# A CIN tower in front of a ranking net: four accumulation chains, three first-layer chunks split into fp32r parts, the half chunk in PSUM, gathers and half of the top net moved ahead

## The chip, the core and the metric

The kernel runs on one core of a Trainium2 chip. The metric is device time in microseconds of one execution, lower is better. The median of three runs of the kernel before is 1762.6 us (1761.63 to 1763.06).

## What is computed

Ids select rows of 32 tables (32 floats each) for 1024 samples; with e[b, h, d] for 32 fields h and 32 dimensions d:

```python
def _cin_forward(inputs, filters):          # twice; 128 outputs each
    x0 = prev = inputs
    for W in filters:
        z = jnp.einsum('bhd,bmd->bhmd', x0, prev).reshape(b, h * m, d)
        cur = jax.nn.relu(jnp.einsum('bpd,pn->bnd', z, W[0]))
        prev = cur; outs.append(cur)
    return jnp.sum(jnp.concatenate(outs, axis=1), axis=-1)
z = _cin_forward(e, (filter_0, filter_1))   # 1024 x 256
h = jnp.concatenate([z, dense_ctx], axis=1)
h = jnp.maximum(h @ W_top1 + b_top1, 0.0)   # 272 x 512
h = jnp.maximum(h @ W_top2 + b_top2, 0.0)   # 512 x 256
y = h @ W_top3
```

The second layer is the bulk: per sample and dimension a 128 x (32 x 128) product, whose 32 parts are then weighted by the 32 fields of x0 and added.

## The kernel before

**Units.** A block is 128 samples (8 blocks). A tile is four dimensions of a block (64 tiles t), 512 columns. A slot is one dimension of a block (256 slots g, four to a tile). A bank is 512 columns of products, that is four fields; a slot has eight banks: four go to ScalarE (A banks, ring of 2), four to VectorE (D banks, ring of 3, D_RING). A step is one A bank and one D bank: 16 steps to a tile. ScalarE's banks are made two slots ahead (A_LEAD = 2).

**First layer.** The symmetric pairs of fields are put into four full chunks and a half one. SP stores a tile of x and copies it six times into x_rep. ScalarE copies one replica to PSUM (place_r, L283). VectorE multiplies it by the others: z1_chunk (L401), 512 columns each, five a tile, at the steps of Z1_AT. TensorE multiplies four chunks as fp32 (l1, L504; an fp32 matmul shows as two instructions) and the half chunk in one fp32r matmul (L508), for which ScalarE writes a rounded copy (half_high, L289) and VectorE the rest on rows 64 to 127 (half_low, L407). Result in bank L1_BANK; relu1 (ScalarE, L295) and p_low (VectorE, L412) take it as a rounded part and a rest, sum1 (VectorE, L421, L424) adds it up for the top net. L1_AT and L1_END place the chunks in steps.

**Second layer.** product (L514 to L516) makes a bank by three fp32r matmuls: hi x lo, hi x hi, lo x hi. for_act and for_dve alternate. ScalarE scales its 16 fields (scale_bank, L303, 128 columns each) into `scaled`, GpSimd adds the 16 to 8 (L230), 4 (L233) and 2 (L238, `fold`). VectorE starts two chains from these two and adds its own 16 fields (multiply_add, L440); the last lands in PSUM, merge (L446) adds the other chain, sum2 (L456, L459) takes the relu and adds it over the dimensions of the block. At block ends TensorE transposes the sum (turn_sum2, L536), ScalarE takes it (L310).

**What sets the order.** Each engine's program is written out in steps: for each step c of a slot an engine does its bank, and then what the step tables name. On VectorE such an operation comes after the third of the four multiply-adds of the bank (q % 4 == 2). Engines wait on counters: TensorE writes D bank n only when VectorE has finished the multiply-adds of bank n - 3:

```python
def for_dve(g, c):
    n = D_BANKS * g + c
    if n >= D_RING:
        pe.wait_ge(mac, H_BANK * (n - D_RING + 1))
```

**Others.** GpSimd gathers the next block's 32 fields (L223) between slots, two a slot for block 1, else one. At the end come 8 outputs of the first top layer (L571 to L573), 4 of the second (L578), 2 of the third (L584), with relus on ScalarE (L345, L350, L354) and one DMA for y.

Of the kernel before, what the change touches and what calls it, by code (L numbers as in the profile page):

```python
# [38 lines left out]
TURNS = 4  # L39
Z1_OPS = SHIFTS + 1  # L40
# [19 lines left out]

def build_dlrm(nc, ctx_t, ids, tables, w_top1, b_top1, w_top2, b_top2, w_top3, filt0, filt0_t, mask0, filt1, ident, out):
    es = ExitStack()
    with es:
# [118 lines left out]
        def _(sp):  # L182
# [34 lines left out]
            sp.dma_start(out.rearrange("b o -> o b"), y[:]).then_inc(y_out, 16)  # L217
# [3 lines left out]
        def _(pool):  # L221
# [5 lines left out]
            def fold_products(g):  # L227
# [405 lines left out]
```

## Time and profile before

| | |
|---|---|
| median of the runs | 1762.6 us |
| profiled execution, its time | 1763.09 us |
| its span (first to last instruction) | 1761.3 us |
| TensorE matmuls busy | 1690.2 us (96%) |
| VectorE busy | 1551.7 us (88%) |
| GpSimd busy | 1393.8 us (79%) |
| ScalarE busy | 1270.4 us (72%) |
| mean granted TensorE clock | 0.998 of full |

The span lacks 1.8 us of what a run's time counts, and the profiled execution is 0.5 us above the median. PE is TensorE's matmuls, PEld its weight loads, DVE VectorE, ACT ScalarE, POOL GpSimd, SP the queue of DMAs. L514 is line 514 of the kernel. An engine's share of busy time averages over the tile; who bounds is read from the waits and from the distances of starts.

### The profile page before, as it was taken

What the parts mean: (1) busy time and instruction counts of PE and PEld (TensorE: products, weight loads), DVE (VectorE), ACT (ScalarE), POOL (GpSimd) and SP (SyncE); (2) the same over time, 40 slices, a digit from 0 to 9 for tenths busy, and PEclk for the clock granted to TensorE, in tenths of its full rate; (3) what the DMA queues carried; (4) which work ended last, traced back from release to release, by engine and by line L of the source; (5) the groups of instructions that cost most, each with busy time, mean ns of one, the idle gap of its engine ahead of it and who ended that gap; (6) DMA issues with size and microseconds to landing.
All of it is one profiled execution on the core that took longest, in us unless ns stands there. A gap on an engine that the chain in (4) does not pass through costs nothing.

```text
span 1761.3 us, 27261 instructions
## 1 busy us (share of the span) xinstructions
PE 1690.2 (96%) x6808; PEld 1278.6 (73%) x6808; DVE 1551.7 (88%) x5159; ACT 1270.4 (72%) x4315; POOL 1393.8 (79%) x1044
## 2 busy tenths in 40 slices
PE   0699999999999999999999999999999999999998
PEld 0376777777777777777777777777777777777773
DVE  0688999999999999999999999999999999999981
ACT  1477777777777777777777777777777777777772
POOL 7399988888888888888888888888888867766770
PEclk9999999999999999999999999999999999999999
DMA  4422221221222222122122212212221221222000
GB/s 112 160 64 64 82 62 61 81 78 46 81 81 62 61 81 80 44 81 81 60 63 81 78 46 81 81 58 65 82 78 45 81 79 54 64 79 75 2 1 1
DMA packets 84369, 119.47 MB, mean 68 GB/s; under 512 B 13201, under 2 KB 34321, under 8 KB 84082
## 3 DMA queue, kind: packets, MB, share of 16 engines
q1 hardware_dynamic: 75586, 112.73, 19.9%
q0 software_dynamic: 8192, 4.21, 1.7%
q8 instruction: 54, 0.88, 0.2%
q14 instruction: 105, 0.86, 0.2%
q10 hardware_dynamic: 432, 0.79, 0.1%
HBM read 109.29 MB, written 8.39 MB: 67 GB/s over the span
## 4 chain that ended last, share of the span: by engine, by line
PE 88%; POOL 8%; issue 2%; DVE 1%; DMA 1%; ACT 0%; ACTq 0%; POOLq 0%; SPq 0%; DVEq 0%
PE ps L516 25%; PE ps L515 25%; PE ps L514 25%; PE ps L504 12%; POOL emb L223 3%; POOL scaled L230 2%; POOL scaled L233 1%; PE ps L508 1%; PE ps L578 1%; POOL fold L238 1%; DVE acc L440 1%; PE ps L572 0%; PE ps L573 0%; DMA x_rep<-x_by_field 0%; ACT scaled L303 0%
## 5 line engine op out<-in xcount | busy, mean ns | idle before, releaser
L303 ACT ACTIVATE scaled<-ps,emb 128x128 f32<-128x128 f32 x4096 | 1171.0, 372 | 393.4 <-PE ps L516 388.1
L440 DVE SCALAR_TENSOR_TENSOR acc<-ps,emb,acc 128x128 f32<-128x128 f32 x3328 | 964.0, 343 | 57.1 <-PE ps L516 42.8
L514 PE MATMUL ps<-w_lo,p_hi 128*128 128x512 f32 x2048 | 904.4, 442 | 7.0 <-DVE acc L440 3.5
L516 PE MATMUL ps<-w_hi,p_lo 128*128 128x512 f32 x2048 | 804.7, 393 | 0.0
L515 PE MATMUL ps<-w_hi,p_hi 128*128 128x512 f32 x2048 | 803.0, 392 | 0.0
L230 POOL TENSOR_TENSOR scaled<-scaled 128x1024 f32<-128x1024 f32 x256 | 614.0, 2399 | 234.0 <-ACT scaled L303 232.8
L514 PEld LDWEIGHTS ps<-w_lo,p_hi 128*128 128x128 f32 x2048 | 385.7, 188 | 152.3 <-issue 61.8
L515 PEld LDWEIGHTS ps<-w_hi,p_hi 128*128 128x128 f32 x2048 | 385.1, 188 | 134.3 <-issue 59.7
L516 PEld LDWEIGHTS ps<-w_hi,p_lo 128*128 128x128 f32 x2048 | 384.6, 188 | 83.5
L233 POOL TENSOR_TENSOR scaled<-scaled 128x512 f32<-128x512 f32 x256 | 333.2, 1302 | 20.1
L504 PE MATMUL ps<-z,w_in 128*128 128x512 f32 x512 | 263.0, 597 | 58.3 <-DVE z L401 58.3
L223 POOL DMA_INDIRECT emb<-table,ids_sb x256 | 248.0, 969 | 48.7 <-issue 19.1
L401 DVE TENSOR_TENSOR z<-ps,x_rep 128x512 f32<-128x512 f32 x320 | 217.2, 681 | 4.0 <-ACT ps L283 4.0
L238 POOL TENSOR_TENSOR fold<-scaled 128x256 f32<-128x256 f32 x256 | 189.0, 738 | 20.1
L440 DVE SCALAR_TENSOR_TENSOR acc<-ps,emb,fold 128x128 f32<-128x128 f32 x512 | 155.2, 345 | 52.5 <-PE ps L516 41.7
L504 PEld LDWEIGHTS ps<-z,w_in 128*128 128x128 f32 x512 | 97.4, 191 | 82.7 <-issue 61.0
L440 DVE SCALAR_TENSOR_TENSOR ps<-ps,emb,acc 128x128 f32<-128x128 f32 x256 | 88.7, 347 | 0.0
L446 DVE TENSOR_TENSOR ps<-ps,acc 128x128 f32<-128x128 f32 x256 | 74.1, 289 | 0.0
L459 DVE SCALAR_TENSOR_TENSOR sum_rows<-ps,sum_rows 128x128 f32<-128x128 f32 x248 | 69.6, 281 | 0.0
L283 ACT ACTIVATE ps<-x_rep 128x512 f32<-128x512 f32 x64 | 39.6, 619 | 36.5 <-DMA x_rep<-x_by_field 36.5
L407 DVE TENSOR_TENSOR half_hl<-z,half_hl 64x512 fp32r<-64x512 f32 x64 | 47.8, 747 | 11.1 <-ACT half_hl L289 3.1
L412 DVE SCALAR_TENSOR_TENSOR p_lo<-ps,p_hi 128x512 fp32r<-128x512 f32 x64 | 43.6, 681 | 3.3 <-ACT p_hi L295 3.3
(42 smaller groups left out, 284.4 us busy)
## 6 DMA issues: line engine op xcount, KB each, us to landing
x_rep<-x_by_field SPq DMA_DIRECT2D x381, 256.0 KB, 3.8
x_by_field<-x_t SPq DMA_DIRECT2D x128, 64.0 KB
emb<-table,ids_sb POOLq DMA_INDIRECT x256, 2.4
scaled<-filt SPq DMA_DIRECT2D x1, 2048.0 KB, 12.1
t_w<-w_top SPq DMA_DIRECT2D x2, 512.0 KB
x_rep<-x_by_field ACTq DMA_DIRECT2D x3, 256.0 KB, 4.8
w_in<-filt SPq DMA_DIRECT2D x1, 384.0 KB, 3.5
w_in<-filt_t SPq DMA_DIRECT2D x1, 384.0 KB, 3.7
```

The source lines that it names most:

```text
L223: nc.gpsimd.indirect_dma_start(emb[:, k % 3, f, :], None, tables[f], bass.IndirectOffsetOnAxis(ids_sb[:, k, f:f + 1].bitcast(U32), 0)).the ...
L230: nc.gpsimd.tensor_tensor(scaled[:, s, 0:8, :], scaled[:, s, 0:8, :], scaled[:, s, 8:16, :], ALU.add).then_inc(halved, 1)
L233: nc.gpsimd.tensor_tensor(scaled[:, s, 0:4, :], scaled[:, s, 0:4, :], scaled[:, s, 4:8, :], ALU.add).then_inc(halved, 1)
L238: nc.gpsimd.tensor_tensor(fold[:, s, :, :], scaled[:, s, 0:2, :], scaled[:, s, 2:4, :], ALU.add).then_inc(folded, 1)
L303: one = nc.scalar.activation(scaled[:, g % 3, H_BANK * c + j, :], ps[:, A_AT + n % A_RING, j * N2:(j + 1) * N2], ACT.Copy, scale=field_sca ...
L401: nc.vector.tensor_tensor(z1[:, n, :].rearrange("p (d g r) -> p g d r", d=D_TILE, g=GROUPS), by_group(ps[:, R_BANK, :]), by_group(x_rep[:, ...
L440: nc.vector.scalar_tensor_tensor(to, ps[:, D_AT + n % D_RING, j * N2:(j + 1) * N2], field_scalar(g, H_BANK * (A_BANKS + c) + j), before, A ...
L446: nc.vector.tensor_tensor(chains_end(g), chains_end(g), acc[:, g % 2, 0, :], ALU.add).then_inc(merged, 1)
L504: nc.tensor.matmul(ps[:, L1_BANK, :], w0_in[:, 0, n, :], z1[:, n, :], start=(n == 0), stop=False).then_inc(l1_chunks, 1)
L514: nc.tensor.matmul(to, p_hi[:, t % 2, cols], w1_lo[:, c, :], start=True, stop=False)
L515: nc.tensor.matmul(to, p_hi[:, t % 2, cols], w1_hi[:, c, :], start=False, stop=False)
L516: return nc.tensor.matmul(to, p_lo[:, t % 2, cols], w1_hi[:, c, :], start=False, stop=True)
```

## The change

Constants: CHAINS = 4, SPLIT = 3, SPLIT_FROM = 2, EARLY = 22. GpSimd stops at four sums a slot (two additions, not three). VectorE runs four chains; the ends of three go to `ends`, that of the fourth to PSUM, and once a tile three merges of 512 columns and one 512-column sum2 take the place of four merges and four sums of 128; GpSimd folds the sum at block ends. From tile 2 on chunks 0 to 2 are split into a rounded part (ScalarE, z1_high) and a rest (GpSimd, z1_low), and TensorE multiplies each in three fp32r matmuls. The half chunk's product is written to PSUM by VectorE (half_chunk), comes first, and half_high and half_low read it there. 22 gathers of block 1 are issued before slot 0. The first top layer for samples 0 to 511 starts in the last two slots, its banks are others, and the second half follows the first one's second layer. The steps at which everything happens are new.

```diff
+EARLY = 22
...
+CHAINS = 4
+SPLIT = 3
+SPLIT_FROM = 2
...
-L1_AT = {10: 0, 12: 1, 14: 2}
-L1_END = {0: 3, 2: 4}
+L1_AT = {12: 4, 14: 0, 15: 3}
+L1_END = {0: 1, 2: 2}
+L1_ORDER = (4, 0, 3, 1, 2)
+L1_ORDER_0 = (0, 3, 1, 2)
 P_AT, SUM1_AT = 4, 5
-Z1_AT = {0: 0, 2: 1, 8: 2, 10: 3, 12: 4}
-HALF_AT, R_AT, RELU_AT = 14, 15, 3
-TURN_AT = 7
-SUM2_AT = 8
+HALF_AT, HALF_LOW_AT = 6, 9
+Z1_AT = {7: 0, 8: 1, 10: 2, 11: 3}
+Z1_ORDER = (0, 1, 2, 3)
+RELU_AT = 3
+R_AT, HALF_HIGH_AT = 2, 8
+HI_AT = {9: 0, 10: 1, 12: 2}
+LOW_AFTER = {0: 3, 1: 3, 2: 4}
+TURN_AT = 13
+SUM2_AT, SUM2_TAKEN_AT = 15, 1
+FOLD2_AFTER = 1
...
+        def half_product(t):
+            return ps[:, T_BANK if t < 2 else L1_BANK, :]
...
-                pool.wait_ge(halved, 2 * g + 1)
-                nc.gpsimd.tensor_tensor(scaled[:, s, 0:4, :], scaled[:, s, 0:4, :], scaled[:, s, 4:8, :],
...
+                pool.wait_ge(halved, g + 1)
                 if g >= 3:
-                    pool.wait_ge(mac, MACS * (g - 3) + 2)
-                nc.gpsimd.tensor_tensor(fold[:, s, :, :], scaled[:, s, 0:2, :], scaled[:, s, 2:4, :],
+                    pool.wait_ge(mac, MACS * (g - 3) + CHAINS)
+                nc.gpsimd.tensor_tensor(fold[:, s, :, :], scaled[:, s, 0:4, :], scaled[:, s, 4:8, :],
                                         ALU.add).then_inc(folded, 1)
+
+            def z1_low(t, n):
+                pool.wait_ge(z1_hi_ready, SPLIT * (t - SPLIT_FROM) + n + 1)
+                nc.gpsimd.tensor_tensor(z1_lo[:, n, :], z1[:, n, :], z1_hi[:, n, :].bitcast(F32),
+                                        ALU.subtract).then_inc(z1_lo_ready, 1)
...
             for f in range(FIELDS):
                 gather(0, f)
+            for f in range(EARLY):
+                gather(1, f)
             for g in range(SLOTS):
                 fold_products(g)
...
                 if g < BLOCK_SLOTS // 2:
...
+                    if EARLY + g < FIELDS:
+                        gather(1, EARLY + g)
...
+                nc.scalar.activation(z1_hi[:, n, :], z1[:, n, :], ACT.Copy).then_inc(z1_hi_ready, 1)
...
+                act.wait_ge(half_ready, t + 1)
...
+                nc.scalar.activation(half_hl[:], half_product(t), ACT.Copy).then_inc(half_hi, 1)
...
+                    if step in HI_AT and t + 2 < TILES:
+                        z1_high(t + 2, HI_AT[step])
+                    if step == R_AT and 0 < t < TILES - 2:
+                        place_r(t + 2)
...
+            def half_chunk(t):
...
+                nc.vector.tensor_tensor(half_product(t).rearrange("p (d g r) -> p g d r", d=D_TILE, g=GROUPS),
+                                        by_group(ps[:, R_BANK, :]), by_group(x_rep[:, t % 2, 1 + SHIFTS, :]),
+                                        ALU.mult).then_inc(half_ready, 1)
...
-                nc.vector.tensor_tensor(half_hl[64:P, :], z1[64:P, SHIFTS, :], half_hl[64:P, :].bitcast(F32),
+                nc.vector.tensor_tensor(half_hl[64:P, :], half_product(t)[64:P, :], half_hl[64:P, :].bitcast(F32),
                                         ALU.subtract).then_inc(half_lo, 1)
...
-                c, j, chain = q // H_BANK, q % H_BANK, q % 2
...
-                if q < 2:
+                if q < CHAINS:
                     dve.wait_ge(folded, g + 1)
+                    if g:
+                        dve.wait_ge(mac, MACS * g + q - CHAINS + 1)
                     before = fold[:, g % 3, q, :]
                 else:
...
+                to = acc[:, chain, :]
+                if q >= MACS - CHAINS and g >= D_TILE and g % D_TILE == 0:
+                    if q < MACS - 1:
+                        dve.wait_ge(merged, (CHAINS - 1) * (g // D_TILE))
+                    else:
+                        dve.wait_ge(summed, g // D_TILE)
+                if q == MACS - 1:
+                    to = ps[:, T_BANK, (g % D_TILE) * P:(g % D_TILE + 1) * P]
+                elif q >= MACS - CHAINS:
+                    to = ends[:, chain, g % D_TILE, :]
                 nc.vector.scalar_tensor_tensor(to, ps[:, D_AT + n % D_RING, j * N2:(j + 1) * N2],
...
+            def merge(t, n):
...
+                nc.vector.tensor_tensor(ps[:, T_BANK, :], ps[:, T_BANK, :], ends[:, n, :, :].rearrange("p s n -> p (s n)"),
                                         ALU.add).then_inc(merged, 1)
...
+            def sum2(t):
+                k = block_of(t)
+                wide = sum2_wide[:, k % 2, :]
...
-                    nc.vector.tensor_scalar(rows, chains_end(g), 0.0, None, ALU.max).then_inc(summed, 1)
...
             for t in range(2):
-                for n in range(Z1_OPS):
-                    z1_chunk(t, n)
-                half_low(t)
+                half_chunk(t)
+                for n in range(SHIFTS):
+                    z1_chunk(t, L1_ORDER_0[n])
+                    if n == 0:
+                        half_low(t)
...
+                    if t and step < CHAINS - 1:
+                        merge(t - 1, step)
+                    if t and step == CHAINS - 1:
+                        sum2(t - 1)
...
                     if step == HALF_AT and t + 2 < TILES:
+                        half_chunk(t + 2)
+                    if step == HALF_LOW_AT and t + 2 < TILES:
                         half_low(t + 2)
...
+                if n == SHIFTS:
+                    pe.wait_ge(half_lo, t + 1)
+                    last = nc.tensor.matmul(ps[:, L1_BANK, :], w0_lhh[:], half_hl[:], start=at == 0, stop=at == SHIFTS)
+                elif n < SPLIT and t >= SPLIT_FROM:
+                    pe.wait_ge(z1_hi_ready, SPLIT * (t - SPLIT_FROM) + n + 1)
+                    nc.tensor.matmul(ps[:, L1_BANK, :], w0_lo[:, n, :], z1_hi[:, n, :], start=at == 0, stop=False)
+                    nc.tensor.matmul(ps[:, L1_BANK, :], w0_hi[:, n, :], z1_hi[:, n, :], start=False, stop=False)
+                    pe.wait_ge(z1_lo_ready, SPLIT * (t - SPLIT_FROM) + n + 1)
+                    last = nc.tensor.matmul(ps[:, L1_BANK, :], w0_hi[:, n, :], z1_lo[:, n, :],
+                                            start=False, stop=at == SHIFTS)
...
+                    if g >= SLOTS - A_LEAD and c == 3:
+                        t1(0, g - (SLOTS - A_LEAD))
+            t1(0, 2)
+            t1(0, 3)
+            pe.wait_ge(t_act, 3)
             turn_sum2(BLOCKS - 1)
...
+            def t2(half):
+                pe.wait_ge(t_act, 4 if half == 0 else 10)
...
+            pe.wait_ge(merged, (CHAINS - 1) * TILES)
+            t2(0)
+            for o in range(4):
+                t1(1, o)
+            t2(1)
+            t3(0)
+            t3(1)
```

## Rows read from the trace of the kernel before

**Rows 1.** The page: the chain that ended last, and one of the costliest groups.

```profile
PE 88%; POOL 8%; issue 2%; DVE 1%; DMA 1%; ACT 0%; ACTq 0%; POOLq 0%; SPq 0%; DVEq 0%
...
L233 POOL TENSOR_TENSOR scaled<-scaled 128x512 f32<-128x512 f32 x256 | 333.2, 1302 | 20.1
```

**Rows 2.** Waits, 200 to 1690 us: us in total, times, longest.

```profile
ACT scaled L303 <- PE ps L516: 350.5, 754, 1.1
...
PEld ps L514 <- issue: 55.4, 232, 0.2
```

**Rows 3.** Timeline of TensorE: start, length, line, tiles, count [idle before].

```profile
801.08 1.02 PE L504 MATMUL ps<-z,w_in 128*128 128x512 f32 x2
...
802.18 0.40 PE L515 MATMUL ps<-w_hi,p_hi 128*128 128x512 f32 x1
...
808.34 0.40 PE L508 MATMUL ps<-half_hl,w_lhh 128*128 128x512 f32 x1
...
834.03 0.40 PE L508 MATMUL ps<-half_hl,w_lhh 128*128 128x512 f32 x1
```

**Rows 4.** Timeline of VectorE in the same tile.

```profile
814.35 0.68 DVE L424 SCALAR_TENSOR_TENSOR sum_wide<-ps,sum_wide 128x512 f32<-128x512 f32 x1
814.95 2.15 DVE L440 SCALAR_TENSOR_TENSOR acc<-ps,emb,acc 128x128 f32<-128x128 f32 x8
...
817.59 0.31 DVE L440 SCALAR_TENSOR_TENSOR ps<-ps,emb,acc 128x128 f32<-128x128 f32 x1
817.82 0.59 DVE L440 SCALAR_TENSOR_TENSOR acc<-ps,emb,fold 128x128 f32<-128x128 f32 x2
818.33 0.28 DVE L446 TENSOR_TENSOR ps<-ps,acc 128x128 f32<-128x128 f32 x1
```

**Rows 5.** Timeline around half_low: in an early tile (ScalarE, VectorE), then a later one.

```profile
127.34 0.65 ACT L289 ACTIVATE half_hl<-z 128x512 fp32r<-128x512 f32 x1
...
128.19 1.38 DVE L440 SCALAR_TENSOR_TENSOR acc<-ps,emb,acc 128x128 f32<-128x128 f32 x5
129.60 1.29 DVE L407 TENSOR_TENSOR half_hl<-z,half_hl 64x512 fp32r<-64x512 f32 x1
...
802.29 0.69 DVE L407 TENSOR_TENSOR half_hl<-z,half_hl 64x512 fp32r<-64x512 f32 x1
803.01 0.35 DVE L440 SCALAR_TENSOR_TENSOR acc<-ps,emb,acc 128x128 f32<-128x128 f32 x1
```

**Rows 6.** Timeline of VectorE and TensorE in the last slots: a bank handed back.

```profile
1713.08 0.60 DVE L440 SCALAR_TENSOR_TENSOR acc<-ps,emb,acc 128x128 f32<-128x128 f32 x2
...
1713.73 0.50 PE L514 MATMUL ps<-w_lo,p_hi 128*128 128x512 f32 x1 [0.26 <-DVE acc L440]
```

**Rows 7.** Timeline of GpSimd and of TensorE's half chunk in the first tiles.

```profile
42.72 0.94 POOL L223 DMA_INDIRECT emb<-table,ids_sb  x1 [0.31 <-issue]
71.43 2.37 POOL L230 TENSOR_TENSOR scaled<-scaled 128x1024 f32<-128x1024 f32 x1 [27.77 <-ACT scaled L303]
...
78.68 2.41 POOL L230 TENSOR_TENSOR scaled<-scaled 128x1024 f32<-128x1024 f32 x1
...
82.36 0.40 PE L508 MATMUL ps<-half_hl,w_lhh 128*128 128x512 f32 x1
...
217.10 0.40 PE L508 MATMUL ps<-half_hl,w_lhh 128*128 128x512 f32 x1
```

**Rows 8.** Timeline of the end, then windows: busy PE, PEld, DVE, ACT, POOL, clock, DMA.

```profile
1721.16 0.35 DVE L440 SCALAR_TENSOR_TENSOR ps<-ps,emb,acc 128x128 f32<-128x128 f32 x1
...
1723.18 0.76 PE L571 MATMUL ps<-ctx_hhl,wc_lhh 96*128 96x512 f32 x1 [0.46 <-ACT sums L310]
...
1729.46 0.80 PE L571 MATMUL ps<-ctx_hhl,wc_lhh 96*128 96x512 f32 x1
...
1735.31 0.80 PE L571 MATMUL ps<-ctx_hhl,wc_lhh 96*128 96x512 f32 x1
...
1700.00:1730.00 30.00, 25.58 (x86) 16.60 (x85) 20.62 (x79) 11.00 (x38) 14.56 (x12) 0.89 0.00 0
```

More of the change, by code:

```diff
@@ L252, in _ @@
                 gather(0, f)
+            for f in range(EARLY):
+                gather(1, f)
             for g in range(SLOTS):
                 fold_products(g)
+                for n, after in LOW_AFTER.items():
+                    t, dd = (g - after) // D_TILE, (g - after) % D_TILE
+                    if dd == 0 and SPLIT_FROM <= t + 2 < TILES:
+                        z1_low(t + 2, n)
                 if g < BLOCK_SLOTS // 2:
-                    for f in (2 * g, 2 * g + 1):
-                        gather(1, f)
+                    if EARLY + g < FIELDS:
+                        gather(1, EARLY + g)
                 else:
@@ L267, in _ @@
                     fold_sum1(g // BLOCK_SLOTS)
+                if g % BLOCK_SLOTS == FOLD2_AFTER and g > BLOCK_SLOTS:
+                    fold_sum2(g // BLOCK_SLOTS - 1)
+            fold_sum2(BLOCKS - 1)
         @block.scalar
@@ new lines, in _, with relu_t1, relu_t2 @@
+                    if step == R_AT and 0 < t < TILES - 2:
+                        place_r(t + 2)
+            def relu_t1(half, o):
+                act.wait_ge(t_mm, 6 * half + o + 1)
+                nc.scalar.activation(hidden[half][:, o * COLS:(o + 1) * COLS], ps[:, TOP1_BANKS[o % len(TOP1_BANKS)], :],
+                                     ACT.Relu, bias=bias1[:, o:o + 1]).then_inc(t_act, 1)
+            def relu_t2(half):
+                for o in range(2):
+                    act.wait_ge(t_mm, 6 * half + 4 + o + 1)
+                    nc.scalar.activation(hidden2[half][:, o, :], ps[:, TOP2_BANKS[o], :],
+                                         ACT.Relu, bias=bias2[:, o:o + 1]).then_inc(t_act, 1)
@@ L352, in _ @@
+            act.wait_ge(small_in, 16 * 5)
+            for o in range(4):
+                relu_t1(0, o)
+            take_sum2(BLOCKS - 1)
+            relu_t2(0)
+            for o in range(4):
+                relu_t1(1, o)
+            relu_t2(1)
             for half in range(2):
                 act.wait_ge(t_mm, 12 + half + 1)
-                nc.scalar.activation(y[0:1, half * COLS:(half + 1) * COLS], ps[0:1, 4 + half, :],
+                nc.scalar.activation(y[0:1, half * COLS:(half + 1) * COLS], ps[0:1, Y_BANKS[half], :],
@@ L427, in multiply_add @@
             def multiply_add(g, q):
-                c, j, chain = q // H_BANK, q % H_BANK, q % 2
+                c, j, chain = q // H_BANK, q % H_BANK, q % CHAINS
                 n = D_BANKS * g + c
@@ L472, in _ @@
                     multiply_add(g, q)
-                    if g and q == 1:
-                        merge(g - 1)
-                    if g and q == 3:
-                        sum2(g - 1)
                     if q % H_BANK != 2:
@@ L489, in _ @@
                         turn_x(block_of(t) + 1, t % T_BLOCK - (T_BLOCK - TURNS))
-            merge(SLOTS - 1)
-            sum2(SLOTS - 1)
+            for n in range(CHAINS - 1):
+                merge(TILES - 1, n)
+            sum2(TILES - 1)
         @block.tensor
@@ L579, in _, with t3 @@
                                                 hidden[half][:, k * COLS:(k + 1) * COLS], start=(k == 0), stop=(k == 3))
                     last.then_inc(t_mm, 1)
-            for half in range(2):
-                pe.wait_ge(t_act, 8 + 2 * (half + 1))
+            def t3(half):
+                if half:
+                    pe.wait_ge(t_act, 12)
                 for k in range(2):
-                    last = nc.tensor.matmul(ps[0:1, 4 + half, :], w3[:, k:k + 1], hidden2[half][:, k, :],
+                    last = nc.tensor.matmul(ps[0:1, Y_BANKS[half], :], w3[:, k:k + 1], hidden2[half][:, k, :],
```

189 lines of the change are left out of this document (103 added, 86 removed).

## The prediction, made blind

> **What bounds the kernel now.** I read the page first: TensorE is busy 96% of the span and carries 88% of the chain that ended last [rows 1]. Then the waits between 200 and 1690 us: ScalarE alone waits 350 us for TensorE's products, and TensorE appears there only with the "issue" gaps of its weight loads, behind nobody else's work [rows 2]. So in the steady part every tile takes what TensorE needs. The matmuls of the half chunk (L508) come 834.03 - 808.34 = 25.69 us apart [rows 3], which is the period of one tile (16 steps). An fp32 chunk (L504) costs what it adds to the distance of the matmuls around it: 802.18 - 801.08 = 1.10 us, less one ordinary distance of 0.23, so 0.87 us [rows 3]. The 96 product matmuls and L508 share the rest: (25.69 - 4 x 0.87) / 97 = 0.229 us each. A step is two products of three matmuls, 1.374 us.
>
> **TensorE's side of the change.** From tile 2 on three of four fp32 chunks become three fp32r matmuls each: 3 x (0.870 - 3 x 0.229) = 0.55 us less, so TensorE alone would need 25.14 us a tile. Two bounds for a split matmul: 0.229 (the product form, same shape and type) and 0.87/2 (half an fp32 chunk); I take the first, since the form is the same.
>
> **VectorE's side.** I price each operation by the distance from its start to the next start, while nothing is waited for. A multiply-add takes 0.2585: eight in 2.15 us, the last of them 0.34 long, (2.15 - 0.34) / 7 [rows 4]. A 512-column operation that reads PSUM takes 0.60 (814.35 to 814.95), a 128-column merge, 0.28 long, by the same overlap of 0.085 some 0.20, and the old sum the same [rows 4]. half_low is dearer: at 129.60 ScalarE's half had long been there (127.34 + 0.65), and yet it began only 0.03 after the multiply-add before it had ended (128.19 + 1.38 = 129.57), where an ordinary successor would have begun 0.085 before that end: 0.11 lost ahead of it [rows 5]. Behind it the next began 0.72 after its start (802.29 to 803.01), not 0.60: 0.12 lost [rows 5].
> Per tile the change removes four merges and four sums (8 x 0.20 = 1.6) and adds three 512-column merges and one 512-column sum (4 x 0.60 = 2.4): +0.8. The first two multiply-adds of a slot (q0, q1) already depend on nothing of each other and take 0.51 for both (817.82 to 818.33), so four chains instead of two make one no cheaper; the bound from below is the 0.23 that one took behind a transpose (817.59 to 817.82) [rows 4]. In total VectorE's work stays under 25.14, so a share of busy time would say that all is well. What matters is where it lies.
>
> **The dense run.** After the change every step from 0 to 11 has exactly one 512-column operation: merges in 0 to 2, sum2 in 3, p_low 4, sum1 5, half_chunk 6, z1 7 and 8, half_low 9, z1 10 and 11. Such a step takes VectorE 4 x 0.2585 + 0.60 = 1.63 us, against TensorE's 1.374 in steps 1 and 3 to 11 (0 and 2 hold a split chunk, 2.06). Through step 2 VectorE still catches up; from step 3 on it falls behind by 0.26 a step. TensorE may be three banks ahead (D_RING): three steps, 4.12, less 0.9 for the product and its hand-over, 1.63 for the bank and 0.13 for its end leave a lag of 1.5 us, used up by about step 9. Before the change the large operations stood two or more steps apart nearly everywhere, and the lag never reached it [rows 2]. From then TensorE stops at the bank, and what it loses it can't win back.
> The period is then the loop "TensorE writes bank 3, VectorE runs through banks 3 to 11, TensorE goes on with bank 14, up to bank 3 of the next tile":
> - the product of bank 3 and the hand-over to VectorE: 0.85 + 0.05 (taken as long as the one from VectorE to TensorE, below)
> - bank 3: 1.63, and 0.13 more because its last multiply-add waits for sum2 to be written (0.68 + 0.05 instead of 0.60): 1.76
> - banks 4 to 8, 10, 11: 7 x 1.63 = 11.42
> - bank 9 with half_low: 1.63 + 0.11 + 0.12 = 1.87
> - the end of the last multiply-add after its slot, 0.085, hand-over to TensorE 0.05 (1713.08 + 0.60 to 1713.73), and the first matmul after a wait, 0.50 long instead of 0.39: 0.11 [rows 6]
> - steps 14, 15, 0, 1, 2 of TensorE: 5 x 1.374 + 3 x 0.687 (split chunks) + 0.870 = 9.80
> Sum: 25.99 us a tile, against 25.69 now. The split gives 0.55 and the dense run takes 0.85. Ending the loop at bank 9 or 10 gives a shorter period (about 25.7), at bank 12 a shorter one still, so bank 11 decides.
>
> **half_low.** Its half now comes from PSUM, not SBUF. Its nearest row is the operation itself, 0.11 + 0.12 above an ordinary one, and I keep that; the other bound is the 0.60 of every other operation that reads PSUM. The row can't say which of its two peculiarities costs it: two SBUF inputs, which the change removes, or rows from partition 64 on, which stay. The Trainium skill, page "VectorE: DVE Perf Modes", section "Two Vector instructions with no wait between them", says that an instruction whose input or output begins in another quadrant of partitions than the last one's starts only when all earlier ones have finished. By that rule the price stays and a tile takes 25.99; were it the two SBUF inputs, 25.75. No run here separates them yet.
>
> **The other engines.** GpSimd loses the 256-column addition (0.74) in each slot and gains three z1_low a tile. It hasn't done this subtraction before; the nearest row is its 512-column addition, 1.30 [rows 1], the upper bound the 1024-column one, 2.4 [rows 7]. 4 x (2.48 + 1.37 + 0.98) + 3 x 1.38 = 23.5 us, below 25.99: hidden. ScalarE gains three copies of about 0.55 a tile; it now waits 350 us of 1490 for TensorE [rows 2], 6 us a tile, so they are hidden; the ring of two banks tolerates the 0.2 to 0.4 by which steps 8 to 10 outrun it. half_chunk costs 0.60 as the z chunk did. x_rep is free and turned as late as now, give or take two steps of 30 us of lead.
>
> **Start.** In the first tiles GpSimd is the bound: with two gathers a slot it needs 78.68 - 71.43 = 7.25 us for the first slot, 29 a tile at that rate [rows 7]. From 82.36 to 217.10 five tiles take 134.74 instead of 128.45: 6.3 us lost [rows 7]. The 22 early gathers follow at 1.25 each (0.94 + 0.31) from 43.7 on and end about 71.2, just when GpSimd gets its first products (71.43) [rows 7]; later slots have at most one gather. Gain 6.3. Against it: the first matmul now waits for half_low instead of z, about 1.4 later, of which TensorE's later work makes up some; and the gathers share GpSimd and the DMA with the first replicas. I take 1.0 (0 to 3).
>
> **End.** The last multiply-add ends at 1721.51, the span at 1761.3, and all between is serial [rows 8]. Now 1.67 us pass up to the first top matmul (1723.18), and the first half's four outputs take 1729.46 - 1723.18 = 6.28 for two and 2 x 1.95 (5.85 for three) for the others: 10.2. The first two are slow because TensorE stood idle before them and runs at 1.2 GHz for a while: the granted clock of 1700 to 1730 is 0.89 [rows 8]. After the change these four lie beside VectorE's last work and the tail of it, which grows: three dependent merges and a sum at 0.68 + 0.03, GpSimd's two additions 1.35, the transpose 0.5: 4.7 us. New is that t2(1) waits for the relu right before it, 0.95. Gain 1.67 + 10.2 - 4.7 - 0.95 = 6.2; if the clock falls as now, 2.4 less. t1(0, 0) sits in slot 254, where VectorE bounds: about 0.5, as much as those slots give elsewhere.
>
> **Sum** against the profiled execution (span 1761.3, time 1763.1; the median is 0.5 less): 62 tiles x 0.30 = +18.6, start of the loop -6.3, first matmul +1.0, end -6.2: +7.1. That is 1770.2, and 1769.7 for the median.
>
> **Rivals.** (1) half_low becomes ordinary: 62 x 0.24 = 15 less, 1755, faster. For it: the two SBUF inputs go, and GpSimd held it up through them in the early tiles (it took 1.29 at 129.60 [rows 5]). Against: it still begins at partition 64. (2) Not slower but far faster: multiply-adds get cheaper in four chains. The run must lose 0.85 over 36 of them, so from 0.235 a piece on TensorE is the bound again: 25.14 a tile, 1769.7 - 62 x 0.85 = 1717. For it: the 0.23 at 817.59 [rows 4]. Against: the independent pair at 817.82. (3) GpSimd's z1_low is as dear as the 1024-column addition: above 2.1 us a piece GpSimd is the bound; at 2.4 it needs 26.8 a tile, +50, 1820; part of that, with a collision of ScalarE's copies, gives 1780 to 1800.
>
> **Chances.** A tile of 25.99 (own range 1761 to 1776, as hand-overs and the multiply-add are uncertain by a few ns): 0.54. Rival 1: 0.15. Rival 2: 0.15. Rival 3 and its like: 0.16. A measurement tells about 0.2% from nothing, 3.5 us. Faster: 0.15 + 0.12 + 0.03 = 0.30; within: 0.17 + 0.03 = 0.20; slower: 0.50. The range leaves out rival 2 and the far part of rival 3: 1748 to 1788.
>
> **What would show it.** Distance of the half chunk's matmuls 25.99 (25.75, 25.14); the products' first matmul waiting for VectorE's multiply-add several times in each tile, at steps 9 to 14; VectorE without a gap from step 3 to 11 and idle from 12 to 15; start distances 0.2585 and 0.72; no waits of VectorE for fold; the chain that ended last more than half VectorE. A period at 25.14 would make the dense run wrong.

## The result: 1781.2 us, 1.1% slower

The kernel after takes 1781.16 us (median of 4 runs, 1780.89 to 1782.34) against 1762.66 us (4 runs, 1761.63 to 1763.06): a ratio of 1.0107, 95% interval 1.009 to 1.0125. It is slower, as forecast, by 18.5 us where 7.1 were forecast. The profiled execution spans 1780.5 us, before 1761.3, so 19.2 us are to be explained. Where no range stands with a time of an experiment, it is of one run.

First the page of the kernel after: busy time, the chain that ended last, and groups of section 5.

```profile
PE 1699.6 (95%) x6994; PEld 1289.8 (72%) x6994; DVE 1584.5 (89%) x4904; ACT 1349.5 (76%) x4502; POOL 1447.7 (81%) x990
...
PE 54%; DVE 31%; issue 11%; POOL 2%; DMA 1%; ACT 1%; DVEq 0%; ACTq 0%; SPq 0%; POOLq 0%
...
L267 POOL TENSOR_TENSOR z_lo<-z,z_hi 128x512 fp32r<-128x512 f32 x186 | 237.5, 1292 | 0.0
```

Against [rows 1] the chain tells the story: it was 88% TensorE, now VectorE carries 31% of it (a sign given in advance was more than half; the part on the prediction comes back to it). The share of busy time hardly tells it (VectorE 88% before, 89% now).

Next the waits of the kernel after between 200 and 1690 us: us in total, times, longest. They answer to [rows 2].

```profile
ACT scaled L360 <- PE ps L624: 275.1, 509, 1.2
...
PEld ps L622 <- DVE acc L531: 68.1, 173, 0.7
...
PEld ps L622 <- DVE ps L531: 24.9, 61, 0.4
```

The weight loads of TensorE's products (PEld) now wait for multiply-adds: 68.1 + 24.9 us in 57 tiles, some four times a tile. No row of that kind was there before. The matmuls themselves lose less: 26.17 us a tile here against the 25.05 that TensorE needs when it waits for nobody (experiment 8), 1.12. ScalarE's copies (z1_high) wait 0.4 us a tile for VectorE (22.6 us, 57 times), as z1_chunk is late too.

Now one tile on TensorE in the kernel after, which answers to [rows 3]: the half chunk (L604), and the first matmul of a VectorE bank (L622) where it had to wait, 0.50 long instead of 0.40.

```profile
779.62 0.40 PE L604 MATMUL ps<-half_hl,w_lhh 128*128 128x512 f32 x1
...
804.98 0.50 PE L622 MATMUL ps<-w_lo,p_hi 128*128 128x512 f32 x1 [0.23 <-DVE acc L531]
...
805.78 0.39 PE L604 MATMUL ps<-half_hl,w_lhh 128*128 128x512 f32 x1
...
808.25 0.50 PE L622 MATMUL ps<-w_lo,p_hi 128*128 128x512 f32 x1
...
818.66 0.39 PE L624 MATMUL ps<-w_hi,p_lo 128*128 128x512 f32 x1
```

The half chunks are 805.78 - 779.62 = 26.16 us apart; the median over all tiles is 26.17. The last stop of a tile is at 808.25, in bank 14. The matmul at 818.66 is the last of bank 3's product. VectorE over the same place in the kernel after, which answers to [rows 4] and [rows 5]:

```profile
802.96 0.86 DVE L531 SCALAR_TENSOR_TENSOR acc<-ps,emb,acc 128x128 f32<-128x128 f32 x3
803.85 0.69 DVE L487 TENSOR_TENSOR half_hl<-ps,half_hl 64x512 fp32r<-64x512 f32 x1
804.57 1.13 DVE L531 SCALAR_TENSOR_TENSOR acc<-ps,emb,acc 128x128 f32<-128x128 f32 x4
...
807.84 0.35 DVE L531 SCALAR_TENSOR_TENSOR ps<-ps,emb,acc 128x128 f32<-128x128 f32 x1
808.10 1.12 DVE L531 SCALAR_TENSOR_TENSOR acc<-ps,emb,fold 128x128 f32<-128x128 f32 x4
809.13 2.15 DVE L531 SCALAR_TENSOR_TENSOR acc<-ps,emb,acc 128x128 f32<-128x128 f32 x8
...
813.58 0.87 DVE L531 SCALAR_TENSOR_TENSOR acc<-ps,emb,fold 128x128 f32<-128x128 f32 x3 [1.10 <-PE ps L624]
...
818.65 0.34 DVE L531 SCALAR_TENSOR_TENSOR acc<-ps,emb,acc 128x128 f32<-128x128 f32 x1
819.09 0.87 DVE L531 SCALAR_TENSOR_TENSOR ends<-ps,emb,acc 128x128 f32<-128x128 f32 x3
819.87 0.68 DVE L553 SCALAR_TENSOR_TENSOR sum_wide<-ps,sum_wide 128x512 f32<-128x512 f32 x1
820.67 0.36 DVE L531 SCALAR_TENSOR_TENSOR ps<-ps,emb,acc 128x128 f32<-128x128 f32 x1
820.94 0.86 DVE L531 SCALAR_TENSOR_TENSOR acc<-ps,emb,fold 128x128 f32<-128x128 f32 x3
```

Here is the forecast loop. Step 11's last multiply-add starts at 807.84, ends at 808.19, and 0.06 later TensorE starts bank 14. VectorE idles 1.10 us before 813.58 (step 0) and less in step 1, and waits once more before bank 3: it is done at 818.99 (818.65 + 0.34) and starts at 819.09, 0.04 after the product's last matmul has ended (818.66 + 0.39). From there it runs without a wait for TensorE to the end of the next step 11. Eight multiply-adds take 2.15 us, as in [rows 4]: four chains make them no cheaper. half_low begins 0.03 after the end of the three ahead of it (802.96 + 0.86 = 803.82), and the next one 0.72 after it, as in [rows 5].

### The profile page after: what moved, and what is told of

Its sections match the earlier page's. It is cut to its first block, busy times and chain, and to the rows that moved or that the text cites. A ratio compares the mean times of both kernels' runs of the same rounds, so it can differ in the third digit from the quotient of the medians.

```text
span 1780.5 us, 28609 instructions
## 1 busy us (share of the span) xinstructions
PE 1699.6 (95%) x6994; PEld 1289.8 (72%) x6994; DVE 1584.5 (89%) x4904; ACT 1349.5 (76%) x4502; POOL 1447.7 (81%) x990
## 4 chain that ended last, share of the span: by engine, by line
PE 54%; DVE 31%; issue 11%; POOL 2%; DMA 1%; ACT 1%; DVEq 0%; ACTq 0%; SPq 0%; POOLq 0%
DVE acc L531 15%; PE ps L622 15%; PE ps L624 13%; PE ps L623 13%; DVE ends L531 4%; PE ps L614 4%; DVE z L469 3%; PE ps L608 2%; PE ps L610 2%; PE ps L607 2%; DVE ps L531 2%; DVE p_lo L492 2%; DVE sum_wide L553 2%; DVE sum_wide L504 2%; POOL emb L250 2%
## 5 line engine op out<-in xcount | busy, mean ns | idle before, releaser
L622 PE MATMUL ps<-w_lo,p_hi 128*128 128x512 f32 x2048 | 850.0, 415 | 17.0 <-DVE acc L531 13.7
L531 DVE SCALAR_TENSOR_TENSOR acc<-ps,emb,acc 128x128 f32<-128x128 f32 x2048 | 583.8, 341 | 25.7 <-PE ps L624 23.7
L622 PEld LDWEIGHTS ps<-w_lo,p_hi 128*128 128x128 f32 x2048 | 384.0, 188 | 199.7 <-DVE acc L531 74.5
L531 DVE SCALAR_TENSOR_TENSOR acc<-ps,emb,fold 128x128 f32<-128x128 f32 x1024 | 301.8, 341 | 63.7 <-PE ps L624 63.5
L262 POOL TENSOR_TENSOR fold<-scaled 128x512 f32<-128x512 f32 x256 | 331.5, 1295 | 20.1
L267 POOL TENSOR_TENSOR z_lo<-z,z_hi 128x512 fp32r<-128x512 f32 x186 | 237.5, 1292 | 0.0
L531 DVE SCALAR_TENSOR_TENSOR ends<-ps,emb,acc 128x128 f32<-128x128 f32 x768 | 220.6, 342 | 10.2 <-PE ps L624 1.8
L340 ACT ACTIVATE z_hi<-z 128x512 fp32r<-128x512 f32 x186 | 126.6, 681 | 24.3 <-DVE z L469 24.2
L540 DVE TENSOR_TENSOR ps<-ps,ends 128x512 f32<-128x512 f32 x192 | 132.1, 688 | 0.2
L604 PE MATMUL ps<-half_hl,w_lhh 128*128 128x512 f32 x64 | 25.7, 402 | 60.1 <-DVE half_hl L487 60.1
L608 PE MATMUL ps<-z_hi,w_hi 128*128 128x512 f32 x186 | 73.7, 396 | 0.0
L610 PE MATMUL ps<-z_lo,w_hi 128*128 128x512 f32 x186 | 73.4, 394 | 0.0
L614 PE MATMUL ps<-z,w_in 128*128 128x512 f32 x140 | 73.2, 611 | 0.0
```

Source lines behind the costliest of these rows:

```text
L262: nc.gpsimd.tensor_tensor(fold[:, s, :, :], scaled[:, s, 0:4, :], scaled[:, s, 4:8, :], ALU.add).then_inc(folded, 1)
L267: nc.gpsimd.tensor_tensor(z1_lo[:, n, :], z1[:, n, :], z1_hi[:, n, :].bitcast(F32), ALU.subtract).then_inc(z1_lo_ready, 1)
L531: nc.vector.scalar_tensor_tensor(to, ps[:, D_AT + n % D_RING, j * N2:(j + 1) * N2], field_scalar(g, H_BANK * (A_BANKS + c) + j), before, A ...
L540: nc.vector.tensor_tensor(ps[:, T_BANK, :], ps[:, T_BANK, :], ends[:, n, :, :].rearrange("p s n -> p (s n)"), ALU.add).then_inc(merged, 1)
L614: last = nc.tensor.matmul(ps[:, L1_BANK, :], w0_in[:, 0, n, :], z1[:, n, :], start=at == 0, stop=at == SHIFTS)
L622: nc.tensor.matmul(to, p_hi[:, t % 2, cols], w1_lo[:, c, :], start=True, stop=False)
```

## The experiments

The period given with each is the median distance of the half chunk's matmuls.

**1. Merges cut to 32 columns** (so the layer's sum lacks most of three chains).

```diff
-                nc.vector.tensor_tensor(ps[:, T_BANK, :], ps[:, T_BANK, :], ends[:, n, :, :].rearrange("p s n -> p (s n)"),
+                nc.vector.tensor_tensor(ps[:, T_BANK, 0:32], ps[:, T_BANK, 0:32], ends[:, n, 0, 0:32],
```

> The changed kernel with its three merges a tile cut to 32 of 512 columns (the other columns stay unmerged, so the output is not the reference's). They lie in steps 0 to 2, before the dense run of steps 3 to 11. VectorE's work falls by about 3 x 0.5 = 1.5 us a tile. Theory of the dense run (the loop leaves bank 3 and comes back to it; steps 0 to 2 are TensorE's): the distance of the half chunk's matmuls stays at 26.17 us, within 0.05. Rival, VectorE's total work bounds the tile: 24.7 to 25.2 us, 60 us off the span.

1781.3 us, period 26.17: 1.5 us less of VectorE's work in a tile changes nothing. Its timeline shows where the time went: the merges take 0.10 instead of 0.60, and the multiply-adds behind them wait for TensorE.

```profile
813.77 0.19 DVE L540 TENSOR_TENSOR ps<-ps,ends 128x32 f32<-128x32 f32 x1
813.87 0.34 DVE L531 SCALAR_TENSOR_TENSOR acc<-ps,emb,fold 128x128 f32<-128x128 f32 x1
815.05 0.87 DVE L531 SCALAR_TENSOR_TENSOR acc<-ps,emb,acc 128x128 f32<-128x128 f32 x3 [0.84 <-PE ps L624]
```

**2. sum1 (step 5) cut to 32 columns** (so the first layer's sum is left out for the rest).

```diff
-                    nc.vector.scalar_tensor_tensor(wide, ps[:, L1_BANK, :], 0.0, wide, ALU.max,
+                    nc.vector.scalar_tensor_tensor(wide[:, 0:32], ps[:, L1_BANK, 0:32], 0.0, wide[:, 0:32], ALU.max,
```

> The changed kernel with sum1 (step 5, inside the dense run) cut to 32 of 512 columns in seven tiles of eight (output not the reference's). VectorE's work falls by 0.5 us, a third of what the merges' cut takes away. Dense run: the period falls by that, 26.17 to about 25.67, some 27 us off the span. Rival, total work: the same 0.5; rival, the split matmuls or another engine bound: no change. With the merges' run beside it only the dense run gives 0 there and 0.5 here.

1754.2 us, 27 less, period 25.68. Two views of this kernel, VectorE and TensorE:

```profile
810.31 0.18 DVE L504 SCALAR_TENSOR_TENSOR sum_wide<-ps,sum_wide 128x32 f32<-128x32 f32 x1
810.41 1.12 DVE L531 SCALAR_TENSOR_TENSOR acc<-ps,emb,acc 128x128 f32<-128x128 f32 x4
```

```profile
792.66 0.40 PE L604 MATMUL ps<-half_hl,w_lhh 128*128 128x512 f32 x1
...
818.38 0.39 PE L604 MATMUL ps<-half_hl,w_lhh 128*128 128x512 f32 x1
```

The two half chunks shown are 25.72 apart, the median of all is 25.68. One operation 0.50 shorter (0.10 to the next start instead of 0.60) takes 0.49 from the period, in full. Three such, in steps 0 to 2, took nothing. The sum of VectorE's work can't explain this pair; the place in the tile does.

**3. No chunk split.**

```diff
-SPLIT_FROM = 2
+SPLIT_FROM = 64
...
-                    if step in HI_AT and t + 2 < TILES:
+                    if step in HI_AT and SPLIT_FROM <= t + 2 < TILES:
```

> The changed kernel without the split: chunks 0 to 2 stay fp32, so ScalarE's three copies and GpSimd's three subtractions a tile are gone too. All three chunks lie in steps 14, 0 and 2, in TensorE's stretch of the loop. Dense run: the period grows by 3 x 0.18 = 0.55, to 26.7 us (span about 1780.5 + 33 = 1814). Rival, GpSimd's or ScalarE's new work is what slows the tile: 25.7 us or less. Rival, VectorE alone bounds: no change, since VectorE's work is the same.

1812.9 us, period 26.67: the split gives 0.50 a tile, though TensorE's stops for VectorE stay. That bears out the loop: the split chunks lie in steps 14, 0 and 2, its TensorE part. ScalarE's copies and GpSimd's subtractions are gone here too, and the run is slower, not faster: their work isn't what bounds the tile.

**4. Only places moved.** Three z1 chunks and the transposition of x on VectorE come two steps later, and ScalarE's and GpSimd's parts with them. Steps 8 and 11 then hold no extra.

```diff
-Z1_AT = {7: 0, 8: 1, 10: 2, 11: 3}
+Z1_AT = {7: 0, 10: 1, 12: 2, 13: 3}
...
-HI_AT = {9: 0, 10: 1, 12: 2}
-LOW_AFTER = {0: 3, 1: 3, 2: 4}
-TURN_AT = 13
+HI_AT = {9: 0, 12: 1, 14: 2}
+LOW_AFTER = {0: 3, 1: 4, 2: 4}
+TURN_AT = 15
```

> The changed kernel with nothing but places moved: z1 chunk 1 from step 8 to 10, chunk 2 from 10 to 12, chunk 3 from 11 to 13, the transpose from 13 to 15, ScalarE's and GpSimd's halves of the chunks one or two steps later with them. The same work on every engine. Dense run: steps 8, 11 are free, the lag stays below what the ring of three tolerates, TensorE bounds again: 25.2 us a tile, 62 x 0.97 = 60 less, 1721 us, faster than both. If VectorE's, GpSimd's or ScalarE's amount of work were the cause: no change, 1781. Against the dense run, in part: GpSimd gets the chunks later and may be late with a fold at block ends, up to 5 us in all.

1728.15 us (1727.87 to 1728.94), ratio to the kernel before 0.9803 (0.9787 to 0.9819), period 25.29. The same operations in other steps are 53 us faster. Its run is 7 us above what was expected, and 0.24 us a tile above experiment 8's 25.05: stops that are left. Weight loads behind multiply-adds, 200 to 1690 us:

```profile
PEld ps L622 <- DVE acc L531: 27.5, 119, 0.5
```

**5. half_low on all rows** of the kernel after (rows 0 to 63 of its operand get the rest too, which isn't what is to be computed).

```diff
-                nc.vector.tensor_tensor(half_hl[64:P, :], half_product(t)[64:P, :], half_hl[64:P, :].bitcast(F32),
+                nc.vector.tensor_tensor(half_hl[:], half_product(t), half_hl[:].bitcast(F32),
```

> The changed kernel with half_low on all 128 rows instead of rows 64 to 127 (rows 0 to 63 of its operand then hold the rest too, so the output isn't the reference's). Theory: the price comes from beginning at another row than the neighbours. Then 0.11 ahead of it and 0.12 behind it go, and, since step 9 lies in the dense run, the period falls from 26.17 to 25.94 us, the run from 1781 to about 1767. Rival: the price belongs to the operation (a subtraction, rounded output): period 26.17, 1781.

1766.6 us, period 25.91. VectorE in this kernel:

```profile
796.17 0.86 DVE L531 SCALAR_TENSOR_TENSOR acc<-ps,emb,acc 128x128 f32<-128x128 f32 x3
796.94 0.68 DVE L487 TENSOR_TENSOR half_hl<-ps,half_hl 128x512 fp32r<-128x512 f32 x1
797.54 1.12 DVE L531 SCALAR_TENSOR_TENSOR acc<-ps,emb,acc 128x128 f32<-128x128 f32 x4
```

It begins 0.77 after the three ahead of it, and the next 0.60 later: an ordinary operation, though it handles twice the rows. The edit changes the first row and the number of rows together. Another place of the kernel after separates the two, an operation on 64 rows that begins at row 0:

```profile
19.14 0.56 DVE L431 TENSOR_TENSOR w_lo<-w_in,w_hi 128x384 fp32r<-128x384 f32 x1 [10.81 <-ACT w_hi L322]
19.62 0.34 DVE L434 SCALAR_TENSOR_TENSOR w_lhh<-w_lhh,mask,w_in 64x128 fp32r<-64x128 f32 x1
```

It begins 0.08 before the end of the one ahead of it (19.70), as an ordinary successor does. So the price is that of starting at row 64. That agrees with the Trainium skill, page "VectorE: DVE Perf Modes", section "Two Vector instructions with no wait between them": a start in another quadrant waits for all earlier operations. Here that costs 0.11 ahead and 0.12 behind, and 0.26 in the period.

**6. sum2 two multiply-adds earlier,** so that the last one of step 3 finds it written.

```diff
+                    if t and step == CHAINS - 1 and q % H_BANK == 0:
+                        sum2(t - 1)
                     if q % H_BANK != 2:
                         continue
...
-                    if t and step == CHAINS - 1:
-                        sum2(t - 1)
```

> The changed kernel, sum2 emitted two multiply-adds earlier (behind the first of step 3), so that the last multiply-add finds it written and doesn't wait; nothing else moved. Theory (the run of steps 3 to 11 sets the period, and what the wait costs in it is paid each tile): 0.19 to 0.20 less a tile, period 25.98, about 1769. Rival (the 0.18 a tile above the forecast lie elsewhere, in hand-overs between VectorE and TensorE): period 26.1 or more, 1778 or more.

1767.7 us, period 25.97, as expected. VectorE in this kernel:

```profile
812.44 0.68 DVE L553 SCALAR_TENSOR_TENSOR sum_wide<-ps,sum_wide 128x512 f32<-128x512 f32 x1
813.03 0.60 DVE L531 SCALAR_TENSOR_TENSOR ends<-ps,emb,acc 128x128 f32<-128x128 f32 x2
```

Nothing waits behind sum2 any more: 0.59 to the next start instead of 0.80. It is VectorE's wait for a result of its own, and it was in the period with its full 0.20.

**7. Without the early gathers** (two a slot in the first 16 slots).

```diff
-            for f in range(EARLY):
-                gather(1, f)
...
-                    if EARLY + g < FIELDS:
-                        gather(1, EARLY + g)
+                    for f in (2 * g, 2 * g + 1):
+                        gather(1, f)
```

> The changed kernel without the 22 early gathers: two a slot in the first 16 slots, as before the change. Theory: the first tile periods grow to 28 or 29 us again, the steady period stays 26.17, and the run takes 1781 + 4 to 6 = 1785 to 1787. The gain is a little smaller here than the 6.3 us of the kernel before, because a tile takes longer anyway and hides some. Rival (the early gathers only shifted the wait to the start): 1781.

1786.0 us, 4.8 more. The fourth to sixth periods are 27.3, 28.4 and 27.7 instead of 26.2 (4.9 more in all); all later ones are the same.

**8. Spread, half_low on all rows, sum2 early,** together: the edits of experiments 4 and 6, and the one shown. half_low here multiplies ScalarE's half by a column of 0 (rows 0 to 63) and -1 (64 to 127), which two operations fill at the start, so all is computed.

```diff
-                nc.vector.tensor_tensor(half_hl[64:P, :], half_product(t)[64:P, :], half_hl[64:P, :].bitcast(F32),
-                                        ALU.subtract).then_inc(half_lo, 1)
+                nc.vector.scalar_tensor_tensor(half_hl[:], half_hl[:].bitcast(F32), low_rows[:], half_product(t),
+                                               ALU.mult, ALU.add).then_inc(half_lo, 1)
```

> The kernel with the places spread (28 to 31 us shorter runs came from that alone: 1728.2), and in addition half_low on all 128 rows through a column that is 0 for rows 0 to 63 and -1 for the others (the output is the reference's again), and sum2 behind the first multiply-add of step 3. Theory: VectorE's three longest steps get shorter by 0.12 to 0.23 each, what is left of TensorE's waits behind VectorE (26 us) mostly goes, period 25.14 to 25.20, 1719 to 1722. Rival: TensorE's own matmuls set the 25.29 us of that kernel already (its split chunks cost more than three product matmuls): 1728.

(The "28 to 31" in it is a slip: 1781.2 - 1728.2 is 53.) 1712.3 us (1711.87 to 1713.04), ratio to before 0.9711 (0.9695 to 0.9728), 7 to 10 below what was expected. TensorE's half chunks, and one wait row, 200 to 1690 us:

```profile
775.42 0.39 PE L610 MATMUL ps<-half_hl,w_lhh 128*128 128x512 f32 x1
...
800.46 0.39 PE L610 MATMUL ps<-half_hl,w_lhh 128*128 128x512 f32 x1
```

```profile
PEld ps L628 <- DVE acc L537: 0.8, 2, 0.5
```

Here 25.05 us is what TensorE needs by itself; the blind figure of 25.14 was 0.09 too high. In steps without first-layer work the products come 0.227 apart (median), not 0.229.

**9. The kernel before, with early gathers only.**

```diff
+            for f in range(22):
+                gather(1, f)
...
-                    for f in (2 * g, 2 * g + 1):
-                        gather(1, f)
+                    if 22 + g < FIELDS:
+                        gather(1, 22 + g)
```

> The kernel before the change with one thing added: 22 gathers of block 1 ahead of slot 0, and one a slot for the other ten. Theory (the first tiles were bound by GpSimd and lost 6.3 us there): the tiles between the second and the eighth half chunk all take 25.7, and the run 1762.7 - 6.3 = 1756.4. Rival (the early gathers shift GpSimd's first work and the first matmul as much): 1760 to 1763.

1756.3 us (1755.2 to 1757.4), ratio 0.9964 (0.9952 to 0.9977), 7.2 below the kernel before in the same comparison (1763.5). From the second on the early periods are 25.69. This part of the change is worth what was said (6.3), alone.

**10. Kernel 8 with no chunk split.**

```diff
-SPLIT_FROM = 2
+SPLIT_FROM = 64
```

ScalarE's copies (z1_high) are still made here, though nothing reads them.

> The last kernel (1712.3 us, 25.05 a tile) with no chunk split: SPLIT_FROM is 64. There TensorE waits for nobody in a tile, so what the split is worth shows by itself. Forecast from the blind terms: 3 x (0.870 - 3 x 0.229) = 0.55 a tile: period 25.60, run 1712.3 + 62 x 0.55 = 1746. Rival (a split chunk costs more than three product matmuls, or its waits do): 25.4 to 25.5.

1743.0 us, period 25.55. TensorE in this kernel:

```profile
787.50 0.40 PE L610 MATMUL ps<-half_hl,w_lhh 128*128 128x512 f32 x1
...
813.05 0.39 PE L610 MATMUL ps<-half_hl,w_lhh 128*128 128x512 f32 x1
```

The split of three chunks is worth 25.55 - 25.05 = 0.50 (0.55 forecast), the same 0.50 as in experiment 3. Without any split this kernel still needs 0.14 less a tile than the kernel before (25.69), whose ordinary matmuls follow each other at 0.229 to 0.230 on average, where these do at 0.228. That was in no term of the forecast, and what causes it wasn't tried.

**11. Kernel 8 with the fourth chunk split too.**

```diff
-SPLIT = 3
+SPLIT = 4
...
-L1_AT = {12: 4, 14: 0, 15: 3}
-L1_END = {0: 1, 2: 2}
-L1_ORDER = (4, 0, 3, 1, 2)
+L1_AT = {12: 4, 14: 0}
+L1_END = {0: 1, 1: 2, 2: 3}
+L1_ORDER = (4, 0, 1, 2, 3)
...
-HI_AT = {9: 0, 12: 1, 14: 2}
-LOW_AFTER = {0: 3, 1: 4, 2: 4}
+HI_AT = {9: 0, 12: 1, 14: 2, 15: 3}
+LOW_AFTER = {0: 3, 1: 4, 2: 4, 3: 5}
```

> The 1712.3 us kernel with the fourth full chunk split too (SPLIT = 4, first-layer order 4, 0, 1, 2, 3 at steps 12, 14, 0, 1, 2). TensorE needs 0.870 - 0.687 = 0.18 less a tile: 24.87, and 62 x 0.18 = 11 less: 1701. GpSimd gets another 1.25 us a tile, and it waited 2.2 us a tile for ScalarE; VectorE waited 0.8. Rival: one of the two, or ScalarE's copy at step 15, becomes late, and the period stays 25.0 to 25.3: 1710 to 1728.

1805.1 us (1803.14 to 1810.67), ratio 1.0248 (1.0228 to 1.0268), period 26.54, worse than either bound of mine. TensorE, then GpSimd, in this kernel:

```profile
807.80 0.50 PE L616 MATMUL ps<-z_lo,w_hi 128*128 128x512 f32 x1 [1.39 <-POOL z_lo L269]
```

```profile
799.08 2.56 POOL L269 TENSOR_TENSOR z_lo<-z,z_hi 128x512 fp32r<-128x512 f32 x2
801.78 0.96 POOL L252 DMA_INDIRECT emb<-table,ids_sb  x1
802.75 2.40 POOL L259 TENSOR_TENSOR scaled<-scaled 128x1024 f32<-128x1024 f32 x1
805.23 1.29 POOL L264 TENSOR_TENSOR fold<-scaled 128x512 f32<-128x512 f32 x1
806.48 1.26 POOL L269 TENSOR_TENSOR z_lo<-z,z_hi 128x512 fp32r<-128x512 f32 x1
```

The third matmul of the new chunk stands in the middle of TensorE's program and waits for the 1.26 us at 806.48, which stands behind a gather and a slot's two additions on GpSimd. The gather counts: GpSimd issues its last one at 1467.06, and from then on the periods of the same kernel are 24.89 (median of the last ten).

**12. The same with that subtraction one slot earlier.**

```diff
-LOW_AFTER = {0: 3, 1: 4, 2: 4, 3: 5}
+LOW_AFTER = {0: 3, 1: 4, 2: 4, 3: 4}
```

> The kernel with four split chunks (1805.1 us), GpSimd's subtraction for the fourth one slot earlier: LOW_AFTER 4 instead of 5 for it. In the 1805 us kernel TensorE stood for that result once a tile (1.39 us at 807.80), while its input had been there since 801.45 and GpSimd did a gather and two sums first (801.78 to 806.5). Theory: place alone was the fault, GpSimd's total fits: 24.87 a tile, 1701. Rival: GpSimd's total is too much beside 24.87 (its operations and gathers are about 24.5 there), and VectorE waits for fold or TensorE for the rest instead: 25.0 to 25.4, 1710 to 1735.

1704.8 us (1704.69 to 1704.83), ratio to before 0.967 (0.9654 to 0.9687), the fastest of all. TensorE in this kernel, 24.86 apart (median 24.87):

```profile
771.08 0.39 PE L610 MATMUL ps<-half_hl,w_lhh 128*128 128x512 f32 x1
...
795.94 0.39 PE L610 MATMUL ps<-half_hl,w_lhh 128*128 128x512 f32 x1
```

GpSimd's total was not the trouble in an ordinary tile. What is above 1701 lies at the block ends: at six of seven a tile takes 25.6 to 25.8, 0.7 to 0.9 above the others, where kernel 8 shows 0.1. There TensorE stops for the rest of a split chunk, of chunk 1 this time (six times, 0.31 to 0.50 us, first at 303.61), and GpSimd, 11% of the chain in this kernel, has the additions of the block's sums to do as well. The seventh block end, behind the last gather, costs only 0.15. That GpSimd's load causes these stops fits, but no edit tested it.

## Why the prediction was right, and what was mis-sized

**Direction and mechanism: right.** TensorE stopped at VectorE's bank, the dense run decided, and what VectorE needed outside it was free. Experiments 1 and 2 show it with nearly equal edits in different steps, experiment 4 with no work taken away at all.

**Two signs failed.** VectorE was to be idle from step 12 to 15; it was still behind there and idled in steps 0 and 1. And it was to be more than half of the chain that ended last, which shows 31%. The chain of the tile shown goes over to TensorE at 804.98. At 808.25 it doesn't return to VectorE, since the stop there is only 0.15 us longer than the usual distance (the matmul ahead of it starts at 807.87). By the loop VectorE has 15.27 of 26.17 us (the last two rows of the table below), more than half; the view counts it otherwise, and the sign was badly chosen.

**The size was off.** The run got 18.5 us slower, not 7.1. The loop sum was 25.99 us, measured are 26.17. The time 1781.2 lies in the range given, but 5 us outside the likeliest case's own range (1761 to 1776): the range covers it only by the part kept for the third rival, which did not come. That is luck, not foresight. By terms, from the rows of the kernel after:

| term | forecast | measured | from |
|---|---|---|---|
| hand-over to bank 14, first matmul's extra, TensorE's steps 14 to 2, product and hand-over of bank 3 | 10.86 | 10.90 | 819.09 - 808.19 |
| bank 3 with sum2 | 1.76 | 1.85 | 820.94 - 819.09 |
| banks 4 to 11 | 13.38 | 13.42 | rest of 26.17 |

The term that was mis-sized most is "bank 3: 1.63, and 0.13 more because its last multiply-add waits for sum2 to be written": the distance is 820.67 - 819.87 = 0.80 instead of 0.73, and the one after it 0.27 instead of 0.26. Experiment 6 prices the wait at 0.20 a tile. The rest is many small parts: the split gives 0.50 instead of 0.55, half_low's price in the period is 0.26 instead of 0.23. I had taken the hand-over inside VectorE (0.05) from the one between engines. The measured gap between sum2's end (820.55) and the multiply-add is 0.12. An error of 0.18 in 26, times 62, is 11.2 us, nearly all of the 11.4 between 7.1 and 18.5: where a period is repeated this often, each hand-over counts.

**Start.** The early gathers are worth 7 us in the kernel before (experiment 9) and 4.8 in the one after (experiment 7), 6.3 forecast. TensorE's first matmul comes at 60.11 (L604), before at 58.26 (L504): 1.85 later, where 1.0 was taken. From the beginning to the last multiply-add the time grew by 1747.16 - 1721.51 = 25.6 us; less 62 x (26.17 - 25.69) = 29.8 that is -4.2, forecast -5.3. The early gathers' shortfall (1.5) and the later first matmul (0.85) come to more than the 1.1 us missing; the rest isn't attributed. The tiles at block ends have no part in it: they add up to 1.1 us above the period, before to 1.0.

**End.** The last multiply-add ends 33.4 us before the end of the span, before 39.8 [rows 8]: 6.4 gained, 6.2 forecast. From that end to the first t2 matmul the kernel after takes 1751.90 - 1747.16 = 4.7 us, the 4.7 forecast. TensorE and VectorE of the kernel after:

```profile
1749.90 1.02 PE L655 MATMUL ps<-sums,t_w 128*128 128x512 f32 x2
1751.76 0.30 PE L662 MATMUL ps<-eye,sum_wide 128*128 128x128 f32 x1 [0.84 <-ACT x_rep L401]
1751.90 7.09 PE L697 MATMUL ps<-x_rep,t_w 128*128 128x512 f32 x16
```

```profile
1746.81 0.35 DVE L531 SCALAR_TENSOR_TENSOR ps<-ps,emb,acc 128x128 f32<-128x128 f32 x1
1747.19 2.31 DVE L540 TENSOR_TENSOR ps<-ps,ends 128x512 f32<-128x512 f32 x3
1749.53 0.69 DVE L553 SCALAR_TENSOR_TENSOR sum_wide<-ps,sum_wide 128x512 f32<-128x512 f32 x1
```

TensorE worked on t1(0, ...) until 1750.9, stood 0.84 us, and its granted clock stays at the full level (2.4 GHz, 1.00 from 1745 to 1780); before, it fell there [rows 8].

**Sum:** 29.8 - 4.2 - 6.4 = 19.2, the difference of the spans. Forecast 18.6 - 5.3 - 6.2 = 7.1.

**Rivals.** (1) half_low ordinary: no, its distances are as before, and experiment 5 says why. (2) Cheaper multiply-adds: no, 2.15 us for eight. (3) GpSimd's z1_low too dear: no, it takes 1.29 us, as its addition in [rows 1] does, and is hidden (without it the run of experiment 3 is slower).

## What to carry to other kernels

Add up an engine's work over the stretch that its ring can't bridge, not over the whole loop. Here VectorE had 1.5 us of slack in a tile in one place and none in another, and three chunks moved by two steps, with what hangs on them, decided between 1.1% slower and 2% faster. When two engines pass a small ring back and forth, find the last stop in the period and the first bank behind it: in experiments 1, 2, 5 and 6 what lay between them on the late engine counted in full, and what lay outside not at all. And an operation that another engine waits for in the middle of its program belongs ahead of the queue's bulk work: one slot of GpSimd made 1805 or 1705 us.

## What was not expected of the hardware

- A wait for an operation of the same engine cost more than was taken for it: 0.12 from sum2's end to the next start, not 0.05.
- half_low on 128 rows takes 0.60 to the next start, on the upper 64 it takes 0.72 with 0.11 lost ahead of it. Doing twice the rows is cheaper. As an operation with a multiplier column (experiment 8) it takes 0.66, still without loss ahead.
- A stop of TensorE can cost clock as well. In experiment 11 it stood 2.65 us at a block end, and soon after the granted clock went to the half level (1.2 GHz) for a while. TensorE's row, then a window: busy PE, PEld, DVE, ACT, POOL, clock, DMA.

```profile
293.73 0.50 PE L616 MATMUL ps<-z_lo,w_hi 128*128 128x512 f32 x1 [2.65 <-POOL z_lo L269]
```

```profile
295.00:301.00 6.00, 6.00 (x22) 4.78 (x21) 4.14 (x13) 4.24 (x15) 3.48 (x3) 0.75 0.02 3
```

The mean of 0.75 over these 6 us of unbroken work is 3 us at 1.2 GHz. The same comes at six of the seven block ends; the tiles there take 29.4 us (one 30.7), 2.9 more than their neighbours, part of it the longer stop (2.61 to 2.65 instead of 1.39), the rest fits the clock. The stops of 1.39 us in ordinary tiles of the same kernel, and one of 2.08 us at 538.25, bring no such fall.
